# Chunked cross-attention on one core: the loop over batches written out on every engine

### What is the reference?

```python
# N, C, T = 16, 256, 2048; 8 heads of 32; chunks of 64 tokens
q = proj(x,   Wq, bq)            # float32, (N, 32 chunks, 64, 8, 32)
k = proj(ctx, Wk, bk)
v = proj(ctx, Wv, bv)
scores = einsum('bnqhd,bnkhd->bnhqk', q, k) / sqrt(32)
scores = scores + where(mask > 0, 0.0, -1e9)
attn = softmax(scores, axis=-1)
o = einsum('bnhqk,bnkhd->bnqhd', attn, v).reshape(N, T, C)
out = (o @ W_out.T + b_out).transpose(0, 2, 1) * mask + x
mu, var = mean and variance of out over the T tokens
return (out - mu) * rsqrt(var + 1e-5)
# in this case q, k and v are all projections of ctx; x enters only in the residual
```

### What was edited?

`all_steps` no longer emits a loop. All steps, from -12 to the last one (270), are generated one after the other for each engine, with the batch number fixed at 0 and the step number running on. Every wait compares with a constant, every address is a constant, and the branch and register instructions are gone, among them the five registers that the sync engine filled before its waits. The work, its order on each engine, the tiles and the semaphores are as before. One wait of TensorE (for `y_masked`, before the output projection) that was emitted only outside the loop is now emitted in all steps.

```diff
-def wait_all(eng, at, waits, registers):
-
-    values = [(sem, at.b * (per_batch * times) + n * times) for sem, per_batch, n, times in waits]
-    if at.fixed:
-        values = [(sem, value) for sem, value in values if value > 0]
-    else:
-        assert all(n > 0 for _, _, n, _ in waits)
-        for (sem, value), register in zip(values, registers):
-            eng.reg_mov(register, value)
-        values = [(sem, register) for (sem, _), register in zip(values, registers)]
-    for sem, value in values:
+    if value > 0:
         eng.wait_ge(sem, value)
 
 
-def all_steps(eng, step):
-
-    for i in range(FIRST, LOOP_AT):
+def wait_all(eng, at, waits):
+
+    for sem, per_batch, n, times in waits:
+        wait(eng, at, sem, per_batch, n, times)
+
+
+def all_steps(step):
+
+    for i in range(FIRST, LAST):
         step(At(0, i))
-    with eng.Fori(0, LOOPS) as b:
-        for i in range(LOOP_AT, LOOP_AT + SB):
-            step(At(b, i))
-    for i in range(LOOP_AT, LAST - LOOPS * SB):
-        step(At(LOOPS, i))
...
                     wait(pe, at, o_lo_done, SB // 2, 2 * v + 2)
-                    if at.fixed:
-                        pe.wait_ge(v_lo_done, min(at.count(SB // 2, y + 6), 2 * UNITS))
-                        wait(pe, at, y_masked, UB * G, y)
-                    else:
-                        wait(pe, at, v_lo_done, SB // 2, y + 6)
+                    pe.wait_ge(v_lo_done, min(at.count(SB // 2, y + 6), 2 * UNITS))
+                    wait(pe, at, y_masked, UB * G, y)
                     project(vy_bank[:, :], 3, g, o_hi[v % 2], o_lo[v % 2]).then_inc(y_proj, 1)
```

More of the change, by code:

```diff
@@ L62 @@
 FIRST = -12
-LOOP_AT = 27
-LOOPS = N - 3
 LAST = STEPS + 15
@@ L72, in __init__ @@
         self.b, self.i = b, i
-        self.fixed = isinstance(b, int)
     def item(self, lag, period, per_batch, total):
@@ L80, in item @@
         n = i // period
[L81 to L84, removed]
+        return n if 0 <= self.b * per_batch + n < total else None
     def count(self, per_batch, n):
@@ L93, in wait @@
     value = at.b * (per_batch * times) + n * times
[L94 to L97, removed]
-def wait_all(eng, at, waits, registers):
-    values = [(sem, at.b * (per_batch * times) + n * times) for sem, per_batch, n, times in waits]
-    if at.fixed:
-        values = [(sem, value) for sem, value in values if value > 0]
-    else:
-        assert all(n > 0 for _, _, n, _ in waits)
-        for (sem, value), register in zip(values, registers):
-            eng.reg_mov(register, value)
-        values = [(sem, register) for (sem, _), register in zip(values, registers)]
-    for sem, value in values:
-        eng.wait_ge(sem, value)
-def all_steps(eng, step):
-    for i in range(FIRST, LOOP_AT):
-        step(At(0, i))
-    with eng.Fori(0, LOOPS) as b:
-        for i in range(LOOP_AT, LOOP_AT + SB):
-            step(At(b, i))
-    for i in range(LOOP_AT, LAST - LOOPS * SB):
-        step(At(LOOPS, i))
+    if value > 0:
+        eng.wait_ge(sem, value)
+def wait_all(eng, at, waits):
[3 more added lines that the diff above has]
+    for i in range(FIRST, LAST):
+        step(At(0, i))
 def build(nc, x, ctx_in, masks, w_in, b_in, w_out, b_out, out):
@@ L247, in first_unit @@
         def first_unit(at, v):
-            return at.fixed and at.b == 0 and v == 0
+            return at.b == 0 and v == 0
         def ctx_load_of(at):
@@ L319, in _ @@
             sp.dma_start(b_out_col[:, :], b_out.rearrange("(t p) -> p t", p=P)).then_inc(b_loaded, 16)
-            registers = [sp.alloc_register(f"wait{k}") for k in range(5)]
             def step(at):
@@ L326, in step @@
                     spread = v, g = j // 4, j % 4
-                    if at.fixed and at.b == 0 and v < 2 and g == 0:
+                    if at.b == 0 and v < 2 and g == 0:
                         sp.wait_ge(k_zeroed, v + 1)
@@ L340, in step @@
                     waits.append((z_done, UB * G, (v_x - 1) * G, 1))
-                wait_all(sp, at, waits, registers)
+                wait_all(sp, at, waits)
                 if spread is not None:
@@ L365, in step @@
                         sp.dma_start(out_v[at.b + n, g, :, tokens(v)], out_tiles[m]).then_inc(stored[m], 16)
-            all_steps(sp, step)
+            all_steps(step)
             for s in stored:
@@ L443, in _ @@
             pool.wait_ge(k_zeroed, 2)
-            all_steps(pool, step)
+            all_steps(step)
         @block.scalar
@@ L475, in step @@
                     v, half = w // 2, w % 2
-                    if at.fixed and at.b == 0 and v < 2 and half == 0:
+                    if at.b == 0 and v < 2 and half == 0:
                         act.wait_ge(v_zeroed, v + 1)
@@ L548, in step @@
                     nc.scalar.activation(pt_hi[r % 2][:, :], t_bank[r % 2][:, :], ACT.Copy).then_inc(pt_hi_done, 1)
-            all_steps(act, step)
+            all_steps(step)
         @block.vector
@@ L660, in step @@
                        .then_inc(masked_done, 1)
-            all_steps(dve, step)
+            all_steps(step)
         @block.tensor
@@ L749, in step @@
                     v, half = w // 2, w % 2
-                    if at.fixed and at.count(SB // 2, w) <= 5:
+                    if at.count(SB // 2, w) <= 5:
                         wait(pe, at, v_lo_done, SB // 2, w)
@@ L793, in step @@
                     wait(pe, at, o_lo_done, SB // 2, 2 * v + 2)
-                    if at.fixed:
-                        pe.wait_ge(v_lo_done, min(at.count(SB // 2, y + 6), 2 * UNITS))
-                        wait(pe, at, y_masked, UB * G, y)
-                    else:
-                        wait(pe, at, v_lo_done, SB // 2, y + 6)
+                    pe.wait_ge(v_lo_done, min(at.count(SB // 2, y + 6), 2 * UNITS))
+                    wait(pe, at, y_masked, UB * G, y)
                     project(vy_bank[:, :], 3, g, o_hi[v % 2], o_lo[v % 2]).then_inc(y_proj, 1)
-            all_steps(pe, step)
+            all_steps(step)
 _INS = ['x', 'ctx_4096', 'mask_Bx1x4096_ff1', 'L0_xattn_W_in', 'L0_xattn_b_in', 'L0_xattn_W_out', 'L0_xattn_b_out']
```

### Where does the old version spend its time?

The page is one execution under the profiler, slowest core; times in us unless marked ns, Lnnn a source line. Parts: engine busy times, 40 slices in busy tenths (PEclk is TensorE's granted clock), DMA queues, the critical chain, the costliest instruction groups (busy, mean ns, idle before and its releaser), DMA issues.

```text
span 1473.5 us, 40663 instructions
## 1 busy us (share of the span) xinstructions
PE 1327.3 (90%) x14360; PEld 1105.6 (75%) x14360; DVE 1244.2 (84%) x2349; ACT 1127.5 (77%) x2058; POOL 983.4 (67%) x907
## 2 busy tenths in 40 slices
PE   5899999898989989899898998989899898999984
PEld 4788877786868878688686887878778786887872
DVE  5799999797987979889797997979979798899992
ACT  4687887777777777787777877877877777879872
POOL 3477777576775767677676775766756676677763
PEclk9999999999999999999999999999999999999997
DMA  3332354333443243352432533324433343425332
GB/s 93 87 97 77 95 144 113 98 101 92 120 114 113 82 114 118 94 142 79 126 106 69 144 94 116 101 80 131 116 101 94 103 117 107 132 78 144 87 109 72
DMA packets 105734, 154.68 MB, mean 105 GB/s; under 512 B 14432, under 2 KB 48224, under 8 KB 105568
## 3 DMA queue, kind: packets, MB, share of 16 engines
q1 hardware_dynamic: 105568, 152.10, 36.5%
HBM read 84.94 MB, written 33.55 MB: 80 GB/s over the span
## 4 chain that ended last, share of the span: by engine, by line
PE 31%; DVE 22%; ACT 22%; issue 21%; POOL 1%; ACTq 1%; DVEq 1%; DMA 0%; SPq 0%; POOLq 0%
PE qk_bank L692 11%; ACT v_sb L482 9%; DVE v_sb L636 8%; PE vy_bank L692 7%; PE s_bank L717 5%; ACT q_sb L531 3%; PE t_bank L731 3%; DVE q_sb L594 3%; ACT pt_hi L548 3%; DVE probs L617 3%; ACT k_dense L522 3%; PE o_bank L784 2%; DVE stats L647 2%; DVE row_max L580 2%; PE vy_bank L762 2%
## 5 line engine op out<-in xcount | busy, mean ns | idle before, releaser
L440 POOL TENSOR_TENSOR z_sb<-y_sb,x_sb 128x512 f32<-128x512 f32 x128 | 165.7, 1294 | 268.7 <-DVE y_sb L608 188.1
L398 POOL TENSOR_TENSOR probs<-probs,row_inv 128x512 f32<-128x512 f32 x256 | 268.1, 1047 | 7.5 <-DVE row_inv L630 7.4
L636 DVE TENSOR_TENSOR v_sb<-vy_bank,v_sb 64x256 f16<-64x256 f32 x512 | 216.0, 422 | 60.2 <-ACT v_sb L482 55.0
L510 ACT ACTIVATE probs<-probs 128x512 f32<-128x512 f32 x256 | 161.6, 631 | 132.7 <-DVE probs L617 130.0
L430 POOL TENSOR_TENSOR ctx_lo<-ctx_raw,ctx_hi 128x512 fp32r<-128x512 f32 x128 | 162.1, 1288 | 125.0 <-ACT ctx_hi L456 125.0
L717 PEld LDWEIGHTS s_bank<-k_sb,q_sb 128*128 128x128 f16 x3072 | 200.4, 100 | 31.9 <-issue 3.0
L784 PEld LDWEIGHTS o_bank<-pt_hi,v_sb 128*128 128x128 f16 x4096 | 187.3, 98 | 46.5 <-issue 34.5
L784 PE MATMUL o_bank<-pt_hi,v_sb 128*128 128x64 f16 x4096 | 217.5, 194 | 5.1 <-DVE pt_lo L623 3.4
L717 PE MATMUL s_bank<-k_sb,q_sb 128*128 128x128 f16 x3072 | 221.2, 224 | 0.0
L692 PE MATMUL qk_bank<-ctx_hi,w_hi 128*128 128x512 f32 x512 | 191.0, 453 | 28.6 <-DVE q_sb L594 24.1
L531 ACT ACTIVATE q_sb<-qk_bank,q_bias 64x512 f16<-64x512 f32 x256 | 173.7, 679 | 55.1 <-PE qk_bank L692 52.8
(11 more groups left out here) (67 smaller groups left out, 2913.4 us busy)
## 6 DMA issues: line engine op xcount, KB each, us to landing
ctx_raw<-in_ctx_dram SPq DMA_DIRECT2D x64, 512.0 KB, 4.7
k_sb<-k_dense SPq DMA_DIRECT2D x512, 64.0 KB, 2.4
x_sb<-in_x_dram SPq DMA_DIRECT2D x64, 512.0 KB, 5.3
mask<-in_mask_Bx1x_ff_dram SPq DMA_DIRECT2D x64, 256.0 KB, 4.4
out_dram<-out_sb SPq DMA_DIRECT2D x64, 256.0 KB, 4.9
out_dram<-w_rows SPq DMA_DIRECT2D x64, 256.0 KB, 5.8
w_rows<-in_L_xattn_W_in_dram SPq DMA_DIRECT2D x3, 256.0 KB, 5.4
w_rows<-in_L_xattn_W_out_dram SPq DMA_DIRECT2D x1, 256.0 KB, 6.0
```

Source lines behind the costliest of these rows:

```text
L398: pool.tensor_tensor(p3, p3, inv, ALU.mult).then_inc(normed, 1)
L440: pool.tensor_tensor(z_sb[:, v % UB, g, :], y_sb[y % 2][:, :], x_sb[v % 2][:, g, :], ALU.add) \
L636: ins = dve.tensor_tensor(dst, src, hi, ALU.subtract)
```

### How long did it take before?

| | before |
|---|---|
| device time, median of 3 runs (range) | 1468.65 us (1468.11 to 1472.43) |
| the profiled execution: its span | 1473.5 us |
| PE busy | 1327.3 us, 90% |
| DVE busy | 1244.2 us, 84% |
| ACT busy | 1127.5 us, 77% |
| POOL busy | 983.4 us, 67% |
| PE idle before L708, put down to issue | 61.1 us, 12 times |
| PE busy in 257 to 262 us | 0.00 of 5.00 us |
| PE's granted clock in 100 to 190 us, and in 263 to 266 us | 1.00 and 0.56 |
| instructions on the instruction queue (q8) | 149 packets, 2.44 MB |

### What was predicted before the run?

The prediction took TensorE, busy 90% of the span, to pace the kernel. Twelve back branches at 7.1 us cost 85 us, all removed: 1468.65 - 85 = 1383 us, range 1373 to 1400 us.

### Did it help?

The kernel now needs 5.3% less time.

| | before | after |
|---|---|---|
| device time, median of 4 runs (range) | 1468.38 us (1466.19 to 1472.43) | 1391.15 us (1386.79 to 1393.60) |
| ratio to before, with its 95% interval | | 0.947 (0.945 to 0.950) |
| span of the profiled execution | 1473.5 us | 1391.3 us |

Part 1 of the page after, busy time by engine. The work is the same on every engine (14360 matmul records in both); TensorE's busy time fell by 22.6 us, that of the others by 2.3 us or less.

What follows compares the result with a forecast made beforehand.

Steps and rivals of the forecast that it cites:

- two parts: At each loop branch: TensorE idle 5.1 us, then resuming at a lower granted clock, 0.56 just after the first branch.
- the sign: Whole kernel: faster by over 0.3% at chance 0.95, within 0.3% at 0.02, slower at 0.03.
- the mechanism: Before the body's first matmul: TensorE idles 12 times, 61.1 us in all, released by its own issue, then resumes slower.
- the other engines' branches: At the end of each round: the other engines run out of work a little later than TensorE; no price given.
- milder worry: TensorE in straight code: a lower granted clock once it has no pauses, a milder loss; no size given.
- its rival: Long straight code stalls TensorE at 7.1 us, say 20 times: 1525 us; no own chance, slower overall 0.03.
- the step that took 7.1 us as the price of a branch: At the loop's back branches: 89.7 - 82.6 = 7.1 us each, 85 us for twelve, all removed.
- The pace without a branch: In the loop away from a branch: fifteen steps take 77.4 us, so sixteen take 82.6 us.

### Why the time fell by 77 us, and what the prediction had right and wrong

**The cause is TensorE's own twelve taken branches back to the top of a long loop body.** With only TensorE written out the kernel took 1392.3 us, ratio 0.9465 (0.945 to 0.948), the whole gain of the change (0.947); with only TensorE left in the loop it took 1466.9 us, ratio 0.996 (0.994 to 0.999). So the branches of the other four engines and their registers are worth 0.4% (0.1 to 0.6). Nor do the registers matter: with every engine written out, but the batch number, and the wait values and addresses that follow from it, still in registers, the kernel took 1392.6 us.

**The branch costs time where its target is far, and none that can be measured where it is near.** Twelve taken branches to a target a few instructions back, put into the written-out kernel, left it at 1389.8 us; twelve back to the top of the long body, with TensorE alone in the loop, put it at 1466.9 us. TensorE's loop moves 149 packets on its instruction queue where the straight code moves 115, 2.8 more for each branch, and a prefetch hint for the branch brought the packets to 138, the stalls of the profiled execution from 5.1 to 3.3 us and the time to a ratio of 0.992 (0.990 to 0.995). So twelve far branches go with 34 packets more and with stalls of 5.1 us on average (the kernel before), and twelve near ones with 115 packets, as without them, and with an idle time of 0.17 us at the first. That the stall is a wait for those packets is not shown, nor is what fills each microsecond of it. At the first branch of the kernel before, TensorE falls idle at 256.86 us and starts again at 262.33 us; two packets of its instruction queue lie between 258.0 and 258.5 us, and none from there to its start. So the transfer that the trace shows is the smaller part, and what takes the rest stays open.

**The stall has two parts, and both were forecast.** In the profiled executions TensorE's idle time fell from 1473.5 - 1327.3 = 146.2 to 1391.3 - 1304.7 = 86.6 us, by 59.6 us, and its busy time from 1327.3 to 1304.7, by 22.6 us; together 82.2 us, the whole difference of the spans. The second part is the clock. Behind the first stall of 5.5 us it is granted at 0.56 of full speed, and in the 5 us behind each of the twelve at 0.50 to 0.73; from 7 to 14 us behind them it is 1.00 again. The written-out kernel is granted 1.00 from 254 to 1300 us. Seven microseconds behind each stall, times the share of the clock that is missing in them, make 24.7 us in all: an estimate, and near the 22.6 us.

**Right: the sign, and the mechanism: TensorE's stall before the first matmul of the body, once per back branch and released by nothing but its own issue, and the low clock behind it are the price.** The prediction gave the other engines' branches no price, with the remark that these engines run out of work a little later than TensorE; with TensorE alone written out the whole gain came, so this holds. The prediction was 1383 us in a range of 1373 to 1400, and the time is 1391.15 us. Its milder worry, a lower clock once TensorE never pauses, did not come: the clock rose from a mean of 0.968 to 0.989. Nor did its rival, that long straight code stalls TensorE more often than the loop did: the straight code moves 115 packets on TensorE's instruction queue, and the longest wait of a matmul put down to issue is 0.9 us.

**Wrong in size: the step that took 7.1 us as the price of a branch and subtracted twelve of them from the median.** Two errors lie in it.

- The pace without a branch was read as 77.4 us for fifteen steps and stretched to 82.6 us for sixteen. The steps are not equally long: in the kernel after they take 4.9 to 5.7 us. An instruction that comes once per batch gives 82.85 us there. Rounds with a branch came every 89.7 us, so a branch cost 89.7 - 82.85 = 6.85 us and twelve cost 82.2 us, not 85.
- The price came from one execution with a span of 1473.5 us, and was taken off the median of 1468.65 us. The medians lie 77.2 us apart (6.4 us a branch), the profiled spans 82.2 us. The profiled span before lies 5 us above its median, the one after does not, and those 5 us are the rest of the gap of 8 us. Whether an ordinary execution has shorter stalls or a better clock behind them is not shown: only profiled executions show stalls, at 4.7 to 5.5 us each in the one of before. The mean clock does differ between executions of the kernel before: among fourteen of them the fastest, 1463.3 us, had 0.976 and the slowest, 1474.8 us, 0.964.

**The added wait cost nothing.** TensorE now also waits for VectorE's masking before each output projection. The profile puts 22.3 us of short idle times there down to "issue", in 61 cases; in the run without that wait the same 61 cases came to 23.7 us, mostly put down to VectorE. With the wait added the time stayed and the label changed.

### What carries over to other kernels?

Look at the first instruction of a loop body on the engine that paces the kernel: in this kernel idle time put down to issue stood there once per round, 61.1 us in 12 pieces, and was gone with the loop. The count of such stalls was that of the back branches (12 for twelve, 5 for five), but look at the waits for other engines there too: with the prefetch hint two of the twelve stalls, of 2.5 and 2.2 us, stood under VectorE. Write out the program of that engine alone first; here this brought everything, and four engines could have kept their loops. Where the code must stay short, put more work into a round or give a prefetch hint: five branches in place of twelve left 25 us of the 77, the hint 66 (1456.8 - 1391.15).

### What did the runs show of the hardware that was not expected?

The size of the stall at a far branch is not a constant of the engine. In the profiled executions it was 5.1 us on average in the kernel before, 4.8 us with TensorE alone in the loop, 3.3 us with the hint, and 3.4 us with a body of two batches, although that body is twice as long. It varies within one program too: with TensorE alone in the loop it was 3.7 to 5.5 us. What sets the size is not shown.

The price behind the stall varies as well. Against the kernel after, TensorE's busy time was longer by 1.9 us a branch in the kernel before, 1.5 us with the body of two batches and 0.7 us with the hint. With the hint the granted clock stayed at 1.00 in the 5 us behind four of the twelve stalls (of 2.2, 2.5, 3.1 and 3.6 us), and was 0.61 to 0.72 behind the eight others (2.8 to 4.6 us). So the length of the stall alone does not tell whether the clock falls.
